# Graph network kernel: the second key's one-hot tiles compared with a per-partition scalar, five of them issued after the sorted indices

### Which function is being tuned?

```python
def _L0_gnn_ref(inputs, e, edge_index, W1, b1, ...):      # first round
    src = edge_index[0]
    dst = edge_index[1]
    ex1 = e * x[src]
    ex2 = e * x[dst]
    mi = jnp.zeros_like(x).at[dst].add(ex1)
    mo = jnp.zeros_like(x).at[src].add(ex2)
    h = jnp.concatenate([mi, mo, x], axis=1)
    h = jnp.tanh(h @ W1 + b1)
    ...                                                   # three more tanh layers
...
edge_index = jnp.stack([src, dst])
x = _layernorm(x + _L0_gnn_ref(x, edge_weight1, edge_index, ...), axis=-1)
x = _layernorm(x + _L1_gnn_ref(x, edge_weight, edge_attr_3, edge_index, ...), axis=-1)
```

### What was edited?

The second key's one-hots are no longer written by one tensor_tensor with two broadcast operands for seven tiles, but by seven tensor_scalar instructions, each comparing the row of window numbers with one column of `w_f`. The last of the seven signals. The first five groups move from ahead of `near`/`other_i` to behind s_order. The first key's one-hots stay as they were.

```diff
             def ones_of(c, n):
                 ts = slice(U * n, U * n + U)
                 dve.tensor_tensor(oh[:, ts, :], iota[:, :].unsqueeze(1).broadcast_to([P, U, NW]),
                                   w_f[:, c, ts].unsqueeze(2).broadcast_to([P, U, NW]), ALU.is_equal).then_inc(s_oh, 1)
 
+            def ones_by_tile(c, n):
+                for t in range(U * n, U * n + U):
+                    ins = dve.tensor_scalar(oh[:, t, :], iota[:, :], w_f[:, c, t:t + 1], None, ALU.is_equal)
+                ins.then_inc(s_oh, 1)
+
...
                 if s >= 2:
                     select(s - 2)
-            for n in range(AHEAD):
-                ones_of(1, n)
-
             dve.wait_ge(s_size, 1)
...
             ins.then_inc(s_order, 1)
+            for n in range(AHEAD):
+                ones_by_tile(1, n)
 
...
                 if i:
                     payload(i - 1)
                 for n in count_steps(i):
-                    ones_of(1, n)
+                    ones_by_tile(1, n)
                 if i == HEAD:
                     sort_starts(1)
                     sort_steps(1)
```

### What does the profiler show before the change?

One profiled execution on the slowest core, in us unless ns is written; L12 is line 12 of the kernel. 1 busy time (PEld: TensorE's weight loads), 2 busy tenths in 40 slices (PEclk: granted clock), 3 DMA queues, 4 the chain that ended last, 5 costly groups with the idle time before them and its releaser, 6 DMA issues. The chain is left out here.

```text
span 1872.3 us, 25777 instructions
## 1 busy us (share of the span) xinstructions
PE 1273.7 (68%) x6228; PEld 898.3 (48%) x6228; DVE 1216.3 (65%) x3725; ACT 829.1 (44%) x2257; POOL 1048.2 (56%) x1129
## 2 busy tenths in 40 slices
PE   5311119997645543566645677999959999999665
PEld 1201108885222111344445665666626776776554
DVE  9302009998626562233345677999958999998687
ACT  0000006763001111122245596777736666775896
POOL 7777730003766565555566573444458888883244
PEclk8555559998556665689977798999969999999766
DMA  1100000000212223577644576566532333332687
GB/s 37 22 13 13 13 7 1 2 1 11 53 30 60 58 64 89 164 212 204 191 121 141 147 197 161 168 185 190 160 83 55 70 70 70 70 70 60 159 216 194
DMA packets 310023, 179.31 MB, mean 96 GB/s; under 512 B 29294, under 2 KB 303346, under 8 KB 309874
## 3 DMA queue, kind: packets, MB, share of 16 engines
q1 hardware_dynamic: 230658, 116.56, 23.8%
q0 software_dynamic: 29008, 36.18, 7.8%
q10 hardware_dynamic: 50208, 24.93, 4.6%
HBM read 111.48 MB, written 66.07 MB: 95 GB/s over the span
## 5 line engine op out<-in xcount | busy, mean ns | idle before, releaser
L569 POOL DMA_INDIRECT lined<-in_x,other_i x196 | 195.2, 996 | 279.5 <-DVE other_i L1297 192.8
L621 POOL DMA_INDIRECT gat<-x_d,src_i x196 | 260.0, 1327 | 63.0 <-issue 59.4
L580 POOL DMA_INDIRECT placed<-pay,pos_i x196 | 191.7, 978 | 141.0 <-issue 110.3
L561 POOL DMA_INDIRECT gat<-in_x,key_i x196 | 192.8, 984 | 61.8 <-issue 57.0
L914 PE MATMUL bank<-oh,lower 128*128 128x392 bf16 x196 | 78.5, 401 | 168.3 <-DVE junk L1192 86.5
L1403 DVE TENSOR_TENSOR res<-res,bank 128x128 f32 x588 | 167.4, 285 | 33.2 <-DVE res L1403 14.9
L1192 DVE SCALAR_TENSOR_TENSOR junk<-iota,w_f,bank 128x196 f32<-128x196 f32 x392 | 140.0, 409 | 70.9 <-remote 51.0
L1085 PE MATMUL bank<-prod,ident 128*128 128x280 f32 x728 | 180.2, 405 | 0.0
L56 ACT ACTIVATE pos_i<-pos_f 128x4 int32<-128x4 f32 x98 | 20.1, 205 | 332.1 <-DVE junk L1192 248.2
L56 ACT ACTIVATE xt<-bank 128x128 f32<-128x128 f32 x98 | 26.5, 270 | 314.8 <-PE bank L944 181.2
L924 PE MATMUL bank<-tile_oh,sel 128*128 128x196 f32 x784 | 148.6, 343 | 22.9 <-issue 17.8
(11 more groups left out here) (225 smaller groups left out, 3073.0 us busy)
## 6 DMA issues: line engine op xcount, KB each, us to landing
pw<-placed SPq DMA_DIRECT2D x584, 68.0 KB, 2.1
pw<-placed SPq DMA_DIRECT2D x98, 272.0 KB
xin<-in_x_t SPq DMA_DIRECT2D x53, 256.0 KB
placed<-pay SPq DMA_DIRECT2D x49, 272.0 KB
x_d<-res POOLq DMA_DIRECT2D x49, 256.0 KB, 3.8
placed<-pay SPq DMA_DIRECT2D x28, 448.0 KB, 3.2
out<-out ACTq DMA_DIRECT2D x49, 256.0 KB, 2.7
xin<-in_x_t ACTq DMA_DIRECT2D x45, 256.0 KB
```

What stands on the lines that cost most here:

```text
L561: pool.indirect_dma_start(gat[:, t, :], None, x, bass.IndirectOffsetOnAxis(ap=key_i[:, 0, t:t + 1], axis=0)).then_inc(s_gat[t % G], 16)
L569: pool.indirect_dma_start(lined[i % LINED][:, k, :], None, x, bass.IndirectOffsetOnAxis(ap=other_i[:, t:t + 1], axis=0)).then_inc(s_lined[ ...
L580: pool.indirect_dma_start(placed[1].rearrange("t p r -> (t p) r"), bass.IndirectOffsetOnAxis(ap=pos_i[:, 1, t:t + 1], axis=0), pay[i % 4][ ...
L621: pool.indirect_dma_start(gat1[g % 3][:, k, :], None, x1_d, bass.IndirectOffsetOnAxis(ap=src_i[:, t:t + 1], axis=0)).then_inc(c_gat[g % 3] ...
```

### What were the times without the change?

| | before |
|---|---|
| median of 3 runs | 1873.26 us (1872.97 to 1874.07) |
| profiled execution, time / span | 1874.07 us / 1872.3 us |
| TensorE (PE) busy, share of the span | 1273.7 us, 68% |
| VectorE (DVE) | 1216.3 us, 65% |
| GpSimd (POOL) | 1048.2 us, 56% |
| ScalarE (ACT) | 829.1 us, 44% |
| granted TensorE clock, mean | 0.798 |
| VectorE instructions | 3725 |

### Did it help?

Slower: a run takes 1.4% more time than it did.

The changed kernel took 1895.41 us (median of 10 runs, 1891.41 to 1918.75) against 1873.35 us (12 runs, 1869.88 to 1877.51) for the kernel before: ratio of the means 1.0135, 95% interval 1.0103 to 1.0168. It is slower by 22 us; 4 us had been forecast. The profiled execution took 1893.53 us, span 1891.7 us.

A forecast was written before the change was run, and what follows sets the result against it. VectorE's one-hot stream was taken to set the pace: 2.7 us lost at the first payload plus 2.2 us for longer groups delay the sort 4 to 5 us, +3.7 us at the end: 1877.0 us, range 1869.5 to 1884.0.

The forecast's parts named there:

- The one-hots set the pace of the counting steps, GpSimd only just ahead.: Counting steps: three groups take VectorE 4.57 us, then 2.43 us idle; next payload 7.01 us after the ones; gathers just ahead.
- The move frees 2.3 us for `near` and costs 2.7 us at the first payload.: Sort of indices: `near` at 444.6 instead of 446.94; eight groups then delay the first payload from 461.76 to 464.5.
- A group takes 1.62 us instead of 1.51.: Second key's one-hots: seven comparisons, one every 0.23 us, make 1.62 us; 2.2 us more over the later steps' 20 groups.
- Shorter instructions hinder GpSimd's gathers less; then only the gain of the move remains, 1870.5 us.: Rival: tensor_scalars at 0.19 us each, or gathers less hindered, leave only `other_i`'s earlier start: 1870.5 us; faster given 0.26.
- Most of the delay reaches the end.: After counting: the sort starts 4 to 5 us later; payloads and placing follow in order, so +3.7 us at the end.

The follow-up runs named there:

- rows of short tensor_tensors: The changed kernel with each tile of the second key compared by its own tensor_tensor, the key's column broadcast, instead of a tensor_scalar: 1897.67 us, ratio 1.0146 to the kernel before.

### Why the prediction missed the size: the counting loop loses step with GpSimd's gathers

**The main cause.** The new form of the comparison makes the kernel slower, not the place of the five groups: with the form alone the kernel took 1.0123 times the time of before (1.0047 to 1.0199), with the move alone 1.0002 (0.9985 to 1.0020), with both 1.0135 (1.0103 to 1.0168). The loss arises while GpSimd issues its first 64 gathers. That took 94.5 us before and 112.4 us after, 17.9 of the 19.4 us between the two profiled spans. In all ten traces of this case, from the 65th gather to the first placing of a row it takes 199 to 205 us, so the start of the 65th gather sets the rest. GpSimd gathers four tiles to a group and may be seven groups ahead of what TensorE has turned, so the 65th gather needs the turn that stands behind the second key's window starts.

**What fills these 17.9 us.** A gather with its issue takes 1.245 us, 64 of them 80 us. Before, 9.9 us of stretched gathers (longer than their usual 0.94 us) and 5.1 us of waiting came on top: GpSimd's own gathers filled about 90 of the 94.5 us. After, the stretches are 2.0 us, but GpSimd waits 32.4 us, because it has run seven groups ahead and the loop (the steps that write and count the one-hots) is late. Why it is late shows best on VectorE's timeline after:

```profile
504.33 0.69 DVE L1205 TENSOR_TENSOR pay<-bank,wjs 128x512 f32<-128x512 f32 x1 [22.58 <-remote]
```

VectorE stood idle for 22.58 us there; TensorE's signals came 12.0 and 17.2 us after the turn and the projection that sent them.

GpSimd's waits from 440 to 562 us in the trace before (us in total, times, longest):

```profile
POOL lined L569 <- PE bank L944: 5.1, 1, 5.1
```

and from 440 to 566 us after:

```profile
POOL lined L569 <- PE bank L944: 32.4, 6, 13.2
```

**Why the loop is late.** Two parts, separated by the traces with seven short pauses of GpSimd, in which no long gap is left:

```
from near to the starts of the second key, us      old form   new form   difference
without pauses                                       95.7      113.6       17.9
with pauses (no gap)                                 83.6       91.2        7.6
rest: standing on late signals                       12.1       22.4       10.3
```

About 8 us are more VectorE work between `near` (the first of the instructions that form the sorted indices) and the starts, and about 10 us are signals that come late. The 8 us are not longer groups alone: the five groups that the move puts behind `near` are in them, and with the move alone the way from `near` to the first payload was already 3.2 us longer (18.0 against 14.8). All this is arithmetic on single traces, good to 2 or 3 us. Another trace gives late signals more: with only the first five groups tile by tile, so hardly any longer ones, the 65th gather came 111.2 us after the first, against 94.5 before and 112.4 in the changed kernel.

**Point by point.**

- *The one-hots set the pace of the counting steps, GpSimd only just ahead.* Wrong, and the step that failed. Steps without a gap were paced by VectorE, but what reached the end was the start of the 65th gather, which needs both GpSimd's first 64 gathers and the loop's starts, and between them stood late signals: VectorE idle for 22.58 us at one of them, the 65th gather 17.9 us later. The kernel before already stood still for 13 us ahead of the second key's starts, while GpSimd finished its allowed gathers. The forecast summed VectorE's chain, took GpSimd as a bystander, and had no term for signals that come late; that gap stood in the trace before as a wait of ScalarE, 25 us of idle time, with no releaser in the profile.
- *The move frees 2.3 us for `near` and costs 2.7 us at the first payload.* The first half came as said: with the move alone `near` began 4.5 us earlier, 2.2 of them because the stage before ended earlier. The second half was too large: the first payload then began at 460.5 instead of 461.8, or 0.9 us later once the 2.2 us are put back, with groups of the old form. The move cost nothing in the time (1.0002), where the forecast let most of its 2.7 us reach the end. And between the one-hots and the payload lay 2.43 us, not 2.1.
- *A group takes 1.62 us instead of 1.51.* Somewhat too small: 4.95 to 5.42 us for three, 1.65 to 1.81 each. The 0.23 us from start to start was right for most instructions (the median is 0.231 us), but a quarter of them took 0.24 to 0.30, and the mean is 0.243. The 20 groups of the later steps took 34.5 us against 30.5 before, 4.0 more, where 2.2 had been forecast. The Trainium skill, VectorE: DVE Perf Modes, section "The TRN2 errata", says that a large tile pays the latency once and many small tiles pay it each; the trace agrees, 1.51 us in one instruction against 1.65 and more in seven.
- *Shorter instructions hinder GpSimd's gathers less; then only the gain of the move remains, 1870.5 us.* The premise is true and the conclusion did not follow. Stretches fell from 9.9 to 2.0 us and the kernel got slower, as signals that the loop lives on came late while GpSimd gathered without a break. That fewer stretches bring this about is not shown: with only the first five groups tile by tile the first 64 gathers were stretched by 10.2 us, as much as before, and the gaps came all the same.
- *Most of the delay reaches the end.* True: 17.9 us at the 65th gather, 19.4 in the span.

**Shown and not shown.** Pauses of GpSimd, or a hold that lets it be only two groups ahead of the loop, took the gaps out of the counting loop: that its gathers in long rows and the late signals belong together is shown. Whether it is the issue without a break or the number of gathers under way is not told apart, as pauses and hold change both. With the hold the time stayed at 1.0101 (1.0072 to 1.0130): there the 45th gather already had to wait for the second key's starts, 13.1 us, and the 65th came no earlier; and the first long row of gathers after the hold brought a signal that was 21 us late. What ends the lateness is not shown. In the changed kernel VectorE is released at 504.31, as GpSimd begins the last gather that it may (504.22), and in the kernel before ScalarE at 539.7, 1.7 us after that gather's end; but in the changed kernel ScalarE is released at 498.7, and with the form alone ScalarE at 475.0 and VectorE at 479.9, while gathers go on, and in that kernel signals arrive at 504.4 us, 6 us after GpSimd's last gather had ended. Why a semaphore update is late at all is open too. The form of the loop's own groups does not decide: with only the first five groups tile by tile, and the loop's in the old form, gaps of 8 and 14 us came in the loop all the same (1.0068, 1.0052 to 1.0085). Nor is VectorE's time harmless: 0.25 us more for each group of the old kernel cost 1.0052 (1.0009 to 1.0096), mostly through more stretched gathers (15.4 us instead of 9.9). And no kernel was found that keeps the new form and wins the loss back beyond doubt: with pauses it came to 0.9994 (0.9949 to 1.0040) on a chip that scattered by more than 20 us, where the medians of all runs stand 0.5% over the kernel before, and its 65th gather was only 2.3 us earlier than without them. How much of the 22 us late signals alone would give back stays open.

### What carries over to other kernels?

Where two engines feed each other through a ring, count the progress of both through the stage, each with its own waits and stretches, and find which of them stands at the point from which the traces run alike; a change to the other may be free, or may turn the roles around. A wait that the profile gives to no instruction of this core is a question to settle before predicting, above all when it is as long as 12 us and next to the change. A hindrance that the change removes may have been what kept two engines in step; here that was suspected and not shown.

### What did the runs show of the hardware?

- Semaphore updates of TensorE and VectorE arrived up to 25 us after the instruction that makes them, while GpSimd issued indirect gathers with neither a wait nor a stretch (one each 1.245 us). In eight traces (all but the two with pauses), of the updates recorded for instructions that ended between 440 and 560 us, 14 of the 21 that fell behind twelve or more such gathers in a row came over 1 us late, 11 of them over 5 us; of the 106 behind four to eleven, 15 and 8; of the 765 behind fewer than four, or none, 5 and 4. Those last four are the gaps of the kernel with only the first five groups tile by tile; they began right behind stretched gathers, with a row of unbroken ones following. This is a count, not a mechanism. The trace lacks some of the updates, so an update is put down to the instruction that ended just before it, or else to the last one that has none, and the count is good to a few.
- A seven-tile tensor_tensor (1.58 us, two operands in SBUF) stretches a gather from 0.94 to between 1.2 and 2.3 us; rows of short tensor_tensors held one for 4.34 us and one for 12.80 us. The Trainium skill, SBUF — State Buffer, section "SBUF: two separate sides", states that such a VectorE instruction and GpSimd exclude each other on a shared pair of ports, for a whole instruction. The stretched gathers agree; the 12.80 us do not stop at one instruction, as one of that row takes 0.36 us. Short tensor_scalars stretched only 3 of the first 64 gathers, by 2.0 us in all, but 13 of them by 15.0 us, one to 5.08 us, in the kernel with pauses.
